# Four-layer graph network and mixture kernel: early row normalisation, a projection inside the drain, and split shared products

## The chip, the cores and the metric

The kernel runs on one core of a Trainium2 chip. The time is the device time of one execution in microseconds (us). An engine is TensorE (PE; its weight loads are listed as PEld), VectorE (DVE), ScalarE (ACT), GpSimd (POOL) or SyncE (SP, which only starts transfers).

## The reference, cut to what matters

Four layers work on 1250 rows of 512 numbers, each adding to `x`:

```
x = x + graph(layernorm(x), edges)        # (rows + sum over 20000 edges) @ W.T, column norm
x = x + experts16(layernorm(x))           # top 4 of 16 experts, 512 -> 256 -> 512
x = x + attention(layernorm(x), edges)    # 8 heads of 64, softmax over the edges of each node
x = x + ffn(layernorm(x))                 # shared 512 -> 1024 -> 512, plus top 2 of 8 experts
...
h = flat @ in_w.T;  h = silu(h[:, :1024]) * h[:, 1024:]
out_shared = h @ shared_out_w.T + shared_out_b
```

## The kernel before, in words

The 1250 rows are ten tiles of 125 (`TP = 125`, `NT = 10`). Each stage is a block in which every engine has its own list of instructions, in the order in which the Python code writes them; semaphores tie the lists together, and at a block's end all engines meet. Nothing reorders the work: an engine runs its list from top to bottom. Five stages follow each other.

**`adjacency_stage`** counts the edges between nodes. They are sorted by destination, and the ten destination tiles are ten "blocks". For each group of 125 edges DVE writes two one-hot matrices (L230, L232) into a ring of six, and PE multiplies them into the bank `pA` (L276). At a block's end ACT copies the counts twice (L323 into XT, L324 into NM), PE transposes the copy (L288) and ACT copies the result into AT (L331, three copies for a block). When the last block is counted, DVE normalises all ten row tiles: `bn_stats` (L349) and `bn_aggr` (L352) for mean and variance, a square root on ACT (L364), a reciprocal (L354) and the scaling into XN (L357). Then it adds the identity to the ten diagonal blocks of AT (L239).

**`graph_stage`** multiplies XN by AT (L562) and goes on from there. Its end already computes the next stage's router products behind each transposed tile.

**`mixture_stage`** sends rows to sixteen experts. Its end, the drain, fetches the results of each row by indirect transfers that POOL issues (L905), adds them on DVE (L999), and for the last of four rounds normalises tile by tile (`NextNorm`): statistics, ACT's square root (L401), the scaled rows XN (L391), four transposes on PE (L418), ACT's copy into XT (L404). `NextNorm` rotates through four PSUM banks. `load_projections` loads the first head's weights WQK and WV meanwhile.

**`attention_stage`** begins with the projections. PE multiplies V for two heads (`project_v`, L1457: ten tiles, 40 products of 128 columns) and Q and K of head 0 (`project_qk`, L1470: spans of 500, 500 and 250 columns) into the bank `score`. POOL scales the Q half of WQK and its bias by -1/8 first (L1232, L1245). ACT reads each span three times into Q and KHIGH (L1374, L1376), DVE computes the remainders (L1272, L1274), and the first scores follow (L1484). An f32 product is two records in the profile; a product of operands in the reduced format `fp32r` is one. Where accuracy matters the kernel splits both operands into a high and a low `fp32r` part and adds three products, high x high, high x low, low x high.

**`feedforward_stage`** runs the routed experts with such split products (L2095), then the shared part. For each of eight chunks `j` of 128 hidden columns (`HC = 8`) `shared_rows(j)` computes both halves by split products (L2067) in three column spans, which the code numbers `m = 3 * j + i`, ACT applies silu (L1959), DVE multiplies (L1862). Chunks 0 and 1 come ahead of the experts, 2 to 7 behind them, with DVE adding the routed results between (L1893). Last come ten output tiles, each eight f32 products of HID by WSHARED (L2114) and one for the biases (L2117), DVE's add (L1907) and the store (L1665):

```
for t in range(NT):
    ...
    for j in range(HC):
        nc.tensor.matmul(bank[2 + t % 4][0:TP, :], HID(j, t * TP, TP), WSHARED[:, j, :], start=j == 0, stop=False)
    ...
    nc.tensor.matmul(bank[2 + t % 4][0:TP, :], CT[:, t * TP:(t + 1) * TP], EB[:, :], start=False, stop=True).then_inc(shared_mm, 1)
```

## Time and profile before

| | us |
|---|---|
| median of 3 runs | 1619.76 |
| lowest, highest | 1614.93, 1622.31 |
| the profiled execution | 1618.82 |
| its span, first to last instruction | 1617.0 |
| PE busy in the span | 1445.3 |
| DVE, ACT, POOL busy | 734.7, 644.2, 352.6 |

The span is what the views of the profile divide up; the execution's own time is 1.8 us longer. By time from the span's start the stages are: counting to 146, its tail to 162, graph to 324, mixture to 616 (its drain from 572), attention to about 1120, feed-forward to the end, its shared output from 1530.

### The profile page before, as it was taken

The numbers are of one execution on the slowest core, as the hardware profiler recorded it, in microseconds if no ns is written. First come the engines' busy times: TensorE is split into PE (matmuls) and PEld (weight loads), VectorE is DVE, ScalarE is ACT, GpSimd is POOL, SyncE is SP. The second block draws the span as 40 slices with busy tenths as digits, with TensorE's granted clock in tenths as the row PEclk, the third lists the DMA queues.
The fourth block names the chain that finished last, engine by engine and source line by source line (L and its number), as shares of the span: only waits on it lengthen the run. The fifth ranks groups of instructions, "written<-read, shape, count | busy, mean of one in ns | idle before, by whom it ended". The sixth has DMA issues, their size and how long they took to land. (4 is left out here: it accounts for less than half of the span.)

```text
span 1617.0 us, 23033 instructions
## 1 busy us (share of the span) xinstructions
PE 1445.3 (89%) x7478; PEld 1086.9 (67%) x7479; DVE 734.7 (45%) x1438; ACT 644.2 (40%) x1118; POOL 352.6 (22%) x339
## 2 busy tenths in 40 slices
PE   5996999869999827999999999986999999989998
PEld 3565455637666615887887887875878788778733
DVE  6998330591000354674675674678521222123300
ACT  0134223435555423775675775763311222221100
POOL 0000000024222663011111121100031454753100
PEclk9998999959999967999999999997999999999999
DMA  3000992126666751243343343352043556653111
GB/s 95 0 1 0 392 409 108 64 97 200 213 206 208 222 156 40 26 61 62 41 62 61 50 58 46 54 135 69 11 129 99 189 176 226 197 178 103 54 32 32
DMA packets 114378, 184.44 MB, mean 114 GB/s; under 512 B 23264, under 2 KB 45792, under 8 KB 114305
## 3 DMA queue, kind: packets, MB, share of 16 engines
q0 software_dynamic: 39952, 72.72, 20.6%
q1 hardware_dynamic: 74333, 110.73, 19.8%
q8 instruction: 47, 0.77, 0.2%
q14 instruction: 26, 0.21, 0.0%
q10 hardware_dynamic: 20, 0.00, 0.0%
HBM read 95.01 MB, written 70.41 MB: 102 GB/s over the span
## 5 line engine op out<-in xcount | busy, mean ns | idle before, releaser
L1238 POOL DMA_DIRECT2D X<-OUTS x70 | 59.3, 848 | 364.9 <-ACT OUTS L1389 299.8
L1302 DVE TENSOR_TENSOR PTL<-turn,PTH 125x1000 fp32r<-125x1000 f32 (+1 forms) x160 | 121.9, 803 | 34.6 <-ACT PTH L1402 34.0
L1281 DVE CUSTOM_DVE_ANT_0 PROB<-score,NM 125x1250 f32<-125x1250 f32 x80 | 116.4, 1455 | 16.0 <-PE score L1484 15.9
L1402 ACT ACTIVATE PTH<-turn 125x1000 fp32r<-125x1000 f32 (+1 forms) x160 | 102.0, 691 | 52.4 <-PE turn L1519 52.1
L276 PE MATMUL pA<-hot_src,hot_dst 125*125 125x500 bf16 (+1 forms) x576 | 113.1, 351 | 10.5 <-DVE hot_src L232 10.5
L999 DVE SCALAR_TENSOR_TENSOR X<-RES,m_WEIGHT,X 125x512 f32<-125x512 f32 x40 | 29.9, 751 | 200.4 <-DMA RES<-m_rows_out,m_INDEX 200.4
L1107 PEld LDWEIGHTS mbank<-SLOTST,W 128*128 128x128 f32 x752 | 91.7, 195 | 42.5 <-issue 41.4
L1519 PE MATMUL turn<-IDENT,PROB 125*125 125x125 f32 x800 | 106.4, 282 | 9.5 <-DVE PTL L1302 8.9
L1381 ACT ACTIVATE PROB<-PROB,TOP 125x1250 f32<-125x1250 f32 x80 | 107.2, 1340 | 14.5 <-DVE TOP L1281 13.9
L1519 PEld LDWEIGHTS turn<-IDENT,PROB 125*125 125x125 f32 x800 | 98.9, 195 | 17.9 <-issue 17.4
L1484 PE MATMUL score<-KHIGH,Q 128*125 128x500 f32 (+1 forms) x240 | 89.6, 373 | 22.8 <-DVE TOP L1281 18.3
L1107 PE MATMUL mbank<-SLOTST,W 128*128 128x128 f32 x752 | 94.9, 281 | 14.9 <-issue 11.1
L232 DVE TENSOR_SCALAR hot_src<-nodes,src_e 125x1250 bf16<-125x1250 f16 x192 | 103.8, 541 | 0.0
L276 PEld LDWEIGHTS pA<-hot_src,hot_dst 125*125 125x125 bf16 x576 | 71.2, 139 | 47.8 <-DVE hot_src L232 23.1
L1508 PE MATMUL message<-PTH,VS 125*128 125x250 f32 x400 | 99.2, 284 | 0.0
L1508 PE MATMUL message<-PTL,VS 125*128 125x250 f32 x400 | 97.5, 281 | 0.0
L562 PE MATMUL gbank<-AT,XN 125*128 125x500 f32 (+1 forms) x240 | 86.4, 523 | 9.3 <-PEq L124 9.3
L1114 PE MATMUL mbank<-W,HID 128*128 128x512 f32 x188 | 89.5, 599 | 2.3 <-ACT HID L1043 2.2
L1876 DVE TENSOR_TENSOR SLOW<-fbank,SHIGH 128x512 fp32r<-128x512 f32 x48 | 33.1, 692 | 125.1 <-ACT SHIGH L1969 125.1
L1484 PE MATMUL score<-KLOW,Q 128*125 128x500 f32 (+1 forms) x240 | 83.5, 363 | 0.0
L562 PEld LDWEIGHTS gbank<-AT,XN 125*128 125x128 f32 x240 | 46.2, 193 | 49.3 <-issue 47.6
L1508 PEld LDWEIGHTS message<-PTH,VS 125*128 125x128 f32 x400 | 76.6, 192 | 3.0
(377 smaller groups left out, 2880.8 us busy)
## 6 DMA issues: line engine op xcount, KB each, us to landing
X<-OUTS POOLq DMA_DIRECT2D x70, 250.0 KB, 4.0
W<-w SPq DMA_DIRECT2D x32, 512.0 KB, 4.5
WRAW<-out_w POOLq DMA_DIRECT2D x16, 1024.0 KB, 7.1
f_rows_in<-BLANK SPq DMA_DIRECT2D x2, 7424.0 KB, 51.1
m_rows_out<-BLANK SPq DMA_DIRECT2D x1, 14080.0 KB, 38.5
SLOTS<-f_rows_in SPq DMA_DIRECT2D x50, 256.0 KB, 2.7
m_rows_out<-OUT SPq DMA_DIRECT2D x47, 256.0 KB, 3.4
f_rows_out<-BLANK SPq DMA_DIRECT2D x1, 6912.0 KB, 44.4
```

The source lines that it names most:

```text
L232: nc.vector.tensor_scalar(hot_src[:, s * N:(s + 1) * N], nodes[:, :], src_e[:, bass.ds(t + s, 1)], None, ALU.is_equal).then_inc(hot_ready, 1)
L276: last = nc.tensor.matmul(blocks5(out), hot_dst[:, s * TP:(s + 1) * TP], five(hot_src[:, s * N + c0:s * N + c0 + w]), start=opening and s ...
L562: last = nc.tensor.matmul(bank[g % 6][:, 0:w], k.XN[:, s, c * 128:(c + 1) * 128], k.AT[:, s, c0:c0 + w], start=s == 0, stop=s == NT - 1)
L1107: last = nc.tensor.matmul(hbank[h][:, 0:HALF_ROWS], W1[p][:, c, h * 128:(h + 1) * 128], SLOTST[:, c, :], start=c == 0, stop=c == DC - 1)
L1114: last = nc.tensor.matmul(ybank[0][:, :], HID[:, h, :], W2[p][:, h, :], start=h == 0, stop=h == HC - 1)
L1281: nc.vector.tensor_tensor_reduce(out=five(PROB[u % 3][:, :]), in0=blocks5(score[0:TP, 0:1280]), in1=five(k.NM[:, u % NT, :]), scale=1.0, s ...
L1302: nc.vector.tensor_tensor(pt_tiles(PTL, u, t0, n), turn_tiles(t0, n), pt_tiles(k.PTH, u, t0, n), ALU.subtract).then_inc(prob_low, 1)
L1381: nc.scalar.activation(PROB[u % 3][:, :], PROB[u % 3][:, :], ACT.Exp, bias=TOP[:, u:u + 1], scale=-1.0, accum_out=DEN[:, u:u + 1]).then_in ...
L1402: nc.scalar.activation(pt_tiles(k.PTH, u, t0, n), turn_tiles(t0, n), ACT.Copy).then_inc(prob_high, 1)
L1484: last = nc.tensor.matmul(blocks5(score[0:TP, col:col + w * 256 // 250]), Q[:, t * TP:(t + 1) * TP], five(K[:, c0:c0 + w]), start=part == ...
L1508: last = nc.tensor.matmul(message[:, 0:2 * TP], VS[:, q, h, :], P[p % 2][:, q, :], start=q == 0 and part == 0, stop=q == NT - 1 and part == 1)
L1519: last = nc.tensor.transpose(turn_tile(t), PROB[u % 3][:, t * TP:(t + 1) * TP], k.IDENT[0:TP, 0:TP])
```

## The change

Three places are edited, each in all engines' lists.

1. **Adjacency.** ACT computes mean, centred squares and standard deviation of the row tiles 0 to 5 (`EARLY = 6`) behind block 0: six copies with a row sum, six squares with a row sum, one square root. DVE computes their reciprocal and shift between blocks 3 and 4, ACT writes their normalised rows behind block 4. DVE keeps tiles 6 to 9 at the end. ACT's last square root moves ahead of its last three copies. The identity goes to the diagonal blocks 0 to 8 on POOL, each as soon as its block is copied; DVE keeps block 9.
2. **Drain of the mixture.** The four PSUM tiles of the attention stage are allocated before the mixture stage. `NextNorm` there rotates through two banks in place of four, and behind each transposed tile PE computes that tile's V products (`project_first`), and behind tiles 3, 7 and 9 the Q and K products of a span. The bias loads and POOL's scaling for head 0 move to the start of the mixture stage. `project_v(0)` and `project_qk(0)` leave the attention stage, whose ACT and DVE read head 0 from the new banks.
3. **Shared output.** The hidden values and the weights WSHARED are split into high and low parts (ACT copies, DVE subtracts), and each output product becomes three `fp32r` products. The output is computed in two parts of four chunks: `shared_out(0)` behind chunk 3, with the bias product, `shared_out(1)` behind chunk 7. DVE adds each part to X. WSHARED is loaded in two halves, and the routed results are added by five per chunk from chunk 4 on, no longer by four from chunk 3 on.

```diff
@@ adjacency_stage, gpsimd
+                for t in range(NT - 1):
+                    pool.wait_ge(turned_copied, 3 * t + 5)
+                    own_neighbour(nc.gpsimd, t)
@@ vector
-                with dve.Fori(0, NT) as b:
+                with dve.Fori(0, 4) as b:
+                    count_block(b)
+                dve.wait_ge(norm.std, 1)
+                nc.vector.reciprocal(k.RSTD[:, 0:EARLY], k.STD[:, 0:EARLY]).then_inc(norm.rstd, 1)
+                dve.wait_ge(norm.rstd, 1)
+                nc.vector.tensor_tensor(SHIFT, MINUS, k.RSTD[:, 0:EARLY], ALU.mult).then_inc(norm.rstd, 1)
+                with dve.Fori(4, NT) as b:
+                    count_block(b)
...
-                normalise_rows_vector(nc, k, dve, k.X, k.XN, norm, step)
+                for t in range(EARLY, NT):
+                    nc.vector.bn_stats(k.STATS[:, t, :], k.X[:, t, :]).then_inc(norm.stats, 1)
...
-                for t in range(NT):
-                    nc.vector.tensor_tensor(k.AT[:, t, t * TP:(t + 1) * TP], k.AT[:, t, t * TP:(t + 1) * TP],
-                                            k.IDENT[0:TP, 0:TP], ALU.add).then_inc(step, 1)
+                own_neighbour(nc.vector, NT - 1)
@@ mixture_stage
-        nextnorm = NextNorm(sem, "a", bank[0:4])
+        nextnorm = NextNorm(sem, "a", bank[3:5])
...
+                pool.wait_ge(k.bias_in, 48)
+                pool.tensor_scalar(k.BQK[0:DK, :], k.BQK[0:DK, :], -SCALE, None, ALU.mult).then_inc(k.scaled, 1)
+                pool.wait_ge(k.wqk_in[0], 16)
+                pool.tensor_scalar(k.WQK[0][:, :, 0:DK], k.WQK[0][:, :, 0:DK], -SCALE, None, ALU.mult).then_inc(k.scaled, 1)
...
-                nextnorm.tensor(nc, k, pe)
+                def project_first(t):
+                    pe.wait_ge(nextnorm.taken, t + 1)
...
+                    i = t // 4
+                    for c in range(DC):
+                        last = nc.tensor.matmul(bank[i][0:TP, 128 * (t % 4):128 * (t % 4 + 1)], k.XT[:, c, t * TP:(t + 1) * TP], k.WV[:, c, :],
+                                                start=c == 0, stop=c == DC - 1)
+                    if t in (3, 7, 9):
+                        last.then_inc(k.v_mm, 1)
+                        c0, w = SPANS[i]
+                        for c in range(DC):
+                            last = nc.tensor.matmul(bank[5 + i][:, 0:w], k.WQK[0][:, c, :], k.XT[:, c, c0:c0 + w], start=c == 0, stop=c == DC - 1)
+                        last.then_inc(k.proj_mm, 1)
+                nextnorm.tensor(nc, k, pe, project_first)
@@ feedforward_stage, tensor
+                def shared_out(part):
+                    pe.wait_ge(shared_low, part + 1)
+                    for t in range(NT):
+                        pe.wait_ge(late_low, 3 * HP * (part + 1) - 6 - 2 + t * TP // 500 if t * TP < 1000 else 3 * HP * (part + 1) - 6)
...
+                        for j in range(HP):
+                            for n, (rows, weights) in enumerate(((HIDHIGH, SHAREDHIGH), (HIDHIGH, SHAREDLOW), (HIDLOW, SHAREDHIGH))):
+                                last = nc.tensor.matmul(bank[2 + t % 4][0:TP, :], rows[:, j, t * TP:(t + 1) * TP], weights[:, j, :],
...
-                for j in range(2, HC):
+                for j in range(2, HP):
                     shared_rows(j)
...
+                shared_out(0)
+                for j in range(HP, HC):
+                    shared_rows(j)
+                shared_out(1)
```

Before chunk 4 PE waits until DVE has added all ten tiles of the first part (`shared_added` at NT).

Where the instructions stand, at two places. First PE at the end of the mixture stage, before: the 40 transposes of ten tiles and, behind the stage's end, the 40 V products.

```order
L418 MATMUL mbank<-IDENT,XN 128x125 x40
...
L1457 MATMUL score<-WV,XT 125x128 x40
```

Now, from the second tile on (the first Q and K span stands behind the V products of tile 3):

```order
L472 MATMUL turn<-IDENT,XN 128x125 [waits edges_turned]
L472 MATMUL turn<-IDENT,XN 128x125 x3
L1183 MATMUL score<-WV,XT 125x128 [waits t_scaled,wv_in,step]
L1183 MATMUL score<-WV,XT 125x128 x3
L472 MATMUL turn<-IDENT,XN 128x125 [waits step,edges_turned]
L472 MATMUL turn<-IDENT,XN 128x125 x3
L1183 MATMUL score<-WV,XT 125x128 [waits step]
L1183 MATMUL score<-WV,XT 125x128 x3
L1189 MATMUL turn<-XT,WQK 128x500 x4
```

The V products moved across the stage's end and stand between the transposes; semaphore names there are those of an earlier stage that used the same numbers.

Second PE at the shared output, before: behind chunk 7, the transposed counts and the first two output tiles.

```order
L2108 MATMUL fbank<-IDENT,f_CUM 8x125 [waits f_hid_done,shared_in,f_bias_in]
L2108 MATMUL fbank<-IDENT,f_CUM 8x125 x7
L2108 MATMUL fy<-IDENT,f_CUM 8x125 x2
L2114 MATMUL fbank<-WSHARED,HIDFIRST 125x512 x2
L2114 MATMUL fbank<-WSHARED,HIDLATE 125x512 x6
L2117 MATMUL fbank<-EB,WRAW 125x512 [waits cnt_copied]
```

Now the same place stands behind chunk 3, and this is one tile of the first part, cut after the second of its four chunks:

```order
L2271 MATMUL fbank<-IDENT,f_CUM 8x125 [waits first_low,f_bias_in]
L2271 MATMUL fbank<-IDENT,f_CUM 8x125 x7
L2271 MATMUL fy<-IDENT,f_CUM 8x125 x2
L2257 MATMUL fbank<-SHAREDHIGH,HIDHIGH 125x512 [waits f_hid_done,late_low,shared_low]
L2257 MATMUL fbank<-SHAREDLOW,HIDHIGH 125x512
L2257 MATMUL fbank<-SHAREDHIGH,HIDLOW 125x512
L2257 MATMUL fbank<-SHAREDHIGH,HIDHIGH 125x512
L2257 MATMUL fbank<-SHAREDLOW,HIDHIGH 125x512
L2257 MATMUL fbank<-SHAREDHIGH,HIDLOW 125x512
```

Eight instructions of a tile (two records each) became 24 instructions of one record, twelve in each part, and the bias product stays in the first part.

## Rows read from the trace of the kernel before

**Rows 1.** Timeline 146 to 162 us: start, duration, engine, line, tiles [idle before <- releaser].
```profile
146.13 6.02 DVE L349 BATCH_NORM_STATS2 STATS<-X 125x6 f32<-125x512 f32 x10
...
150.19 1.22 ACT L324 ACTIVATE NM<-pA 125x1250 f32<-125x1250 f32 x1
...
152.92 1.28 ACT L364 ACT_TABLE_LOAD   x1
...
154.22 0.30 ACT L364 ACTIVATE STD<-MV,EPSC 125x10 f32<-125x10 f32 x1
...
154.80 4.65 DVE L357 TENSOR_SCALAR XN<-X,MV,RSTD 125x512 f32<-125x512 f32 x10
...
159.37 2.07 DVE L239 TENSOR_TENSOR AT<-AT,IDENT 125x125 f32<-125x125 f32 x10
...
161.76 13.76 PE L562 MATMUL gbank<-AT,XN 125*128 125x500 f32 x27 [9.28 <-PEq L124]
```

**Rows 2.** Groups by line and shape, 54 to 146 us (busy, mean ns | idle before).
```profile
L232 DVE TENSOR_SCALAR hot_src<-nodes,src_e 125x1250 bf16<-125x1250 f16 x138 | 74.7, 541 | 0.0
L230 DVE TENSOR_SCALAR hot_dst<-nodes,dst_e 125x125 bf16 x138 | 34.4, 249 | 6.6 <-PE pA L276 6.6
```

**Rows 3.** Timeline: ScalarE after block 1, and one reading with a row sum.
```profile
70.43 1.07 ACT L331 ACTIVATE AT<-pT 125x500 f32 x2 [13.61 <-PE pT L288]
...
172.62 0.59 ACT L512 ACTIVATE XT<-gbank 128x500 f32<-128x500 f32 x1 [18.10 <-PE gbank L562]
...
173.11 0.19 ACT L512 ACTIVATION_READ_ACCUMULATOR XT<-gbank 128x1 f32 x1
```

**Rows 4.** The bias adds of GpSimd: duration min/median/max, first and last start.
```profile
L1248 POOL TENSOR_TENSOR X<-X,BFF x10: 1262/1271/1285, 624.8 to 635.8; 125x512 f32<-125x512 f32 x10
```

**Rows 5.** Timeline of the drain, 595 to 639 us.
```profile
595.37 1.10 PE L418 MATMUL mbank<-IDENT,XN 125*128 125x125 f32 x4 [23.19 <-DVE XN L391]
...
613.25 1.93 PE L418 MATMUL mbank<-IDENT,XN 125*128 125x125 f32 x8 [1.14 <-DVE XN L391]
...
616.12 10.95 PE L1457 MATMUL score<-WV,XT 128*125 128x128 f32 x80 [0.94 <-PEq L822]
...
626.90 8.56 PE L1470 MATMUL score<-XT,WQK 128*128 128x500 f32 x24
...
630.55 0.67 ACT L1374 ACTIVATE Q<-score,BQK 64x500 fp32r<-64x500 f32 x1 [14.74 <-PE score L1470]
...
638.58 0.47 PE L1484 MATMUL score<-KHIGH,Q 128*125 128x500 f32 x1 [3.12 <-DVE KLOW L1274]
```

**Rows 6.** Windows: us, busy (records) by engine, granted clock, DMA share, GB/s.
```profile
612.00:614.00 2.00, 0.86 (x5) 0.76 (x5) 1.74 (x6) 0.77 (x2) 0.00 (x0) 0.50 0.00 0
...
618.00:620.00 2.00, 2.00 (x11) 2.00 (x11) 0.00 (x0) 0.00 (x0) 0.00 (x0) 0.50 0.28 71
...
620.00:622.00 2.00, 2.00 (x20) 2.00 (x19) 0.00 (x0) 0.00 (x0) 0.00 (x0) 0.96 0.64 194
```

**Rows 7.** Groups by line, 628 to 638.6 us: the readings of the first projections.
```profile
L1376 ACT ACTIVATE KHIGH<-score,BQK 64x500 fp32r<-64x500 f32 (+1 forms) x6 | 3.6, 604 | 0.2
...
L1374 ACT ACTIVATE Q<-score,BQK 64x500 fp32r<-64x500 f32 (+1 forms) x3 | 1.8, 603 | 16.0 <-PE score L1470 15.9
```

**Rows 8.** Windows: twelve products of the experts, and one output tile.
```profile
1416.01:1418.85 2.84, 2.84 (x16) 2.30 (x14) 0.69 (x1) 0.60 (x1) 2.84 (x1) 1.00 0.97 382
...
1538.92:1547.04 8.12, 8.12 (x20) 3.22 (x19) 0.69 (x1) 0.00 (x0) 0.00 (x0) 1.00 0.10 32
```

**Rows 9.** Timeline of the shared output, 1529 to 1547 us.
```profile
1529.85 1.01 PE L2108 MATMUL fbank<-IDENT,f_CUM 125*8 125x125 f32 x8 [0.67 <-DVE HIDLATE L1862]
...
1537.88 1.12 PE L2117 MATMUL fbank<-EB,WRAW 9*125 9x512 f32 x2
...
1538.92 1.98 PE L2114 MATMUL fbank<-WSHARED,HIDFIRST 128*125 128x512 f32 x4
...
1547.14 0.69 DVE L1907 TENSOR_TENSOR X<-X,fbank 125x512 f32<-125x512 f32 x1 [7.35 <-PE fbank L2117]
```

More of the change, by code:

```diff
@@ L122, in adjacency_stage, with own_neighbour @@
         norm = norm_semaphores(sem, "g")
+        summed, early_rows, own_added = sem("summed"), sem("early_rows"), sem("own_added")
+        EARLY = 6
+        SUM, MINUS, SQUARE, SHIFT = (k.STATS[:, i, :] for i in range(4))
+        def own_neighbour(engine, t):
+            engine.tensor_tensor(k.AT[:, t, t * TP:(t + 1) * TP], k.AT[:, t, t * TP:(t + 1) * TP],
+                                 k.IDENT[0:TP, 0:TP], ALU.add).then_inc(own_added, 1)
         with nc.Block() as block:
@@ L799, in mixture_stage @@
         D1 = Sorted(nc, k, ctx, "m_", R1, TOP1)
-        bank = [pb(f"mbank{i}", [128, 512], F32) for i in range(8)]
+        bank = [k.score[:, 512 * i:512 * (i + 1)] for i in range(3)] + [k.turn[:, 512 * i:512 * (i + 1)] for i in range(3)] + [k.message[:, :], k.ff[:, :]]
         ybank, tbank, hbank = bank[0:4], bank[4:6], bank[6:8]
-        nextnorm = NextNorm(sem, "a", bank[0:4])
+        nextnorm = NextNorm(sem, "a", bank[3:5])
         w_ready = [sem(f"w_ready{p}") for p in range(2)]
@@ L1180, in attention_stage, with projected @@
         turn_tile = lambda t: turn[0:TP, 512 * (t // 4) + TP * (t % 4):512 * (t // 4) + TP * (t % 4 + 1)]
+        def projected(g, i, half, w):
+            bank = (turn[:, 1024:1536], message, ff)[i] if g == 0 else score[:, 512 * i:512 * (i + 1)]
+            return bank[half, 0:w]
         def turn_tiles(t0, n):
@@ L1373, in qk_first @@
                         act.wait_ge(proj_mm, 3 * g + i + 1)
-                        nc.scalar.activation(Q[UP, c0:c0 + w], score[UP, 512 * i:512 * i + w], ACT.Identity, bias=BQK[UP, g:g + 1]).then_inc(qk_high, 1)
+                        nc.scalar.activation(Q[UP, c0:c0 + w], projected(g, i, UP, w), ACT.Identity, bias=BQK[UP, g:g + 1]).then_inc(qk_high, 1)
                         for half in (DOWN, UP):
-                            nc.scalar.activation(KHIGH[half, c0:c0 + w], score[DOWN, 512 * i:512 * i + w], ACT.Identity,
+                            nc.scalar.activation(KHIGH[half, c0:c0 + w], projected(g, i, DOWN, w), ACT.Identity,
                                                  bias=BQK[DOWN, g:g + 1]).then_inc(qk_high, 1)
@@ L1616, in feedforward_stage, with place @@
         woutv = d["out_w"].rearrange("e (j p) f -> e p j f", p=128)
+        def place(m):
+            return (ER + m) % 3 if m < 6 else 1 + m % 2 if m < 3 * HP else m % 3
         def end(engine, e):
@@ L1984, in _, with late_rows, split_weights @@
                     nc.scalar.activation(OUT[:, bass.ds(g % 2, 1), :], Y[:, bass.ds(g % 2, 1), :], ACT.Copy).then_inc(y_copied, 1)
+                def late_rows(j):
+                    for i, (c0, w) in enumerate(SPANS):
+                        m = 3 * j + i
+                        act.wait_ge(in_mm, 2 * m + 1)
+                        if m < 8:
+                            act.wait_ge(hid_done, m - 1)
+                        else:
+                            act.wait_ge(late_low, m - 7)
+                        nc.scalar.activation(SILU[m % 2][:, 0:w], bank[2 * place(m)][:, 0:w], ACT.Silu).then_inc(silu_done, 1)
+                        act.wait_ge(hid_done, m + 1)
+                        nc.scalar.activation(HIDHIGH[:, j % HP, c0:c0 + w], SILU[m % 2][:, 0:w], ACT.Copy).then_inc(late_high, 1)
+                def split_weights(part):
+                    act.wait_ge(shared_in, 16 * (part + 1))
+                    if part:
+                        act.wait_ge(shared_mm, NT)
+                    nc.scalar.activation(SHAREDHIGH[:, :, :], WSHARED[:, :, :], ACT.Copy).then_inc(shared_high, 1)
                 chunk_high(2)
+                act.wait_ge(hid_done, 6)
+                for j in range(2):
+                    nc.scalar.activation(HIDHIGH[:, j, :], HIDFIRST[:, j, :], ACT.Copy).then_inc(first_high, 1)
                 for j in range(2, HC):
```

212 lines of the change are left out of this document (143 added, 69 removed).

## The prediction

> **What bounds the kernel now.** I took the stretches that the change touches one by one, each by its timeline, since what matters is which wait ends last there; the windows give the clock, and the groups by line what an operation costs. Three stretches stand on the path from end to end.
>
> The tail of the counting: DVE starts its statistics at 146.13 and ends the identity adds at 161.44, and PE begins the next stage at 161.76 [rows 1]. Between lie a table load and a square root, which come only when ACT is through with its copies, ten scalings of 4.65 us together and ten adds of 2.07. PE sits idle for the last 9.28 us.
>
> The drain of the mixture: DVE sets the pace, for the transposes of tile 0 start at 595.37 and those of tile 8 at 613.25 [rows 5], 2.235 us a tile, and PE is busy for about half of it [rows 6]. Behind it PE works alone: 80 records of V for 10.95 us from 616.12, 24 of Q and K for 8.56, and at 638.58 the first score [rows 5]. ACT waits 14.74 us for PE there.
>
> The shared output: ten tiles of 8.12 us back to back, PE always busy, DVE 0.69 and ACT nothing of each [rows 8]. It is bound by PE's product time alone.
>
> **Part 1, the counting.** Four tiles are left for DVE behind it. ACT's last counts end at 150.19 + 1.22 = 151.4; its square root (0.30) now follows at once and needs no table load, since ACT has the table from its early square root. The reciprocal is done 0.3 later (at 151.95), four scalings of 0.465 and one add of 0.21 end at 154.05 [rows 1]. ACT's last copies move 0.3 us later, to about 153.2, still ahead of that. PE starts 0.3 behind, at 154.35 in place of 161.76: 7.4 us.
>
> What is new on DVE between blocks 3 and 4 are a reciprocal, a product of six numbers and two waits for its own results, about 0.4 us. DVE bounds the counting (109 us of overlapping work in 92, idle only 6.6 [rows 2]), so I count them in full. A POOL add takes 0.31 us if it scales with the row (1.271 for 512 columns [rows 4], 125 here), 1.27 at most. Eight fall beside the counting, each behind the third copy of a block, shortly before DVE waits for PE anyway, 0.7 us a block end (6.6 over nine [rows 2]); I count 0.3 us in all. ACT's early batch is hidden: with a row sum an operation of this width takes 0.59 + 0.19 [rows 3], twelve 9.4, with a table load (1.28 [rows 1]) and two small ones 11.2 us, and ACT is idle for 13.61 us before it turns block 0 [rows 3]. Were the batch longer, a copy would be late first, not PE. The six scalings behind block 4 take 3.6 us, and PE needs ACT again only six edge groups into the next block, 6 x 0.54 = 3.2 us [rows 2] and a set of transposes later; a few tenths at worst. Part 1 gives 7.4 - 0.7 = **6.7 us**. Bounds: 9, if nothing is lost and PE keeps its clock over the shorter pause, and 3, if the adds cost DVE about half of their upper price.
>
> **Part 2, the drain.** Per tile PE has four transposes and eight V records. At the granted clock of 1.00 (2.4 GHz) a V record takes 0.11 us: 20 records stood in the 4 us up to 620, where it was 0.50, and the other 60 in the 6.8 behind it [rows 5, 6]. So V of a tile takes 0.9 us at 2.4 GHz and 1.6 at 1.2. The transposes take 0.9 at 1.2 GHz (eight in 1.93 [rows 5]), and I take half of that at 2.4. The clock stayed at 1.2 GHz under the transposes alone and rose at 620, 4 us after V had filled PE [rows 6]. Now 0.9 + 1.6 = 2.5 us is more than the pace of 2.235, so PE is full from 598.5 on, and I let the clock rise at 603. From there the list adds up: tile 4's transposes end at 605.0, V of tile 3 at 605.9, and the first span of Q and K (8 of the 24 records, 3.4 of the 8.56 us) at 609.3. From there PE is behind DVE and runs through: five more tiles of transposes (2.3), six of V (5.4), the spans of 500 and 250 columns (3.4 and 1.7), which ends at 622.0. The two banks hold nothing up, as ACT copies a tile while PE works on V.
>
> The attention stage opens 0.3 later. ACT's nine readings take 1.8 + 3.6 = 5.4 us [rows 7], DVE's last two remainders and their signals 1.3, and the first score comes at 629.1 in place of 638.58: 9.4 us. But PE now sits idle for 7 us there, before for 3.12 [rows 5], so the clock will be low when the scores start. A unit of scores is two records for each of 1250 columns, 1.15 us at the pitch found below; at 1.2 GHz that is 1.15 more, call it 1.2. POOL's bias adds to X (ten of 1.27) now run beside the first units; they are wanted a head later. Part 2 gives **8.2 us**. Bounds: 10 and 4, the latter if the clock rises 4 us later or the longer pause costs two or three units more. Three transfers on SP and two instructions on POOL move to the start of the mixture, where POOL has nothing to do before the places are known, and their data is asked for 250 us later.
>
> **Part 3, the output.** A tile is now sixteen records and a bias product that takes 1.04 until the next tile (1537.88 to 1538.92 [rows 9]), so the sixteen take 7.08 of the 8.12. Split products of the same shape stand in the experts: twelve records of 512 columns in 2.84 us [rows 8], of which the first 0.1 is the end of earlier transposes; I take 2.75, or 0.229 a record. Ten tiles then take 10 x (2.75 + 1.04) + 10 x 2.75 = 65.4 us in place of 81.2: 15.8. PE waits no longer 0.67 us for the last hidden values [rows 9], and newly waits before chunk 4 until the last tile of the first part is added: 0.69 [rows 9] and two signals, 1.0. The rest of the splitting lies beside PE's chunks of 2 x 12 x 0.229 x 1250 / 512 = 13.4 us. At 0.69 per 512 columns [rows 9] DVE has per chunk 1.4 for the input weights, 3.4 for product and remainder, 3.5 for five routed adds, and in one chunk 2.8 for the output weights: 11.1 at most; ACT has less. Two column spans are always in flight, so that DVE may lag by a span. What follows the last product, an add and a store, stays as it was. Part 3 gives 15.8 + 0.67 - 1.0 = **15.4 us**, bounds 16.5 and 12.5 (a stall of 1 us at each of three joints).
>
> **The sum.** 6.7 + 8.2 + 15.4 = 30.3 us. Against the profiled execution, 1618.82 (the span of 1617.0 and 1.8 around it), that is 1588.5. The median of the runs shown is 0.9 higher, so I predict 1589.5.
>
> **The rivals.** *POOL holds up DVE in the counting.* Each identity add stops DVE's one-hot writes for its whole length, and the idle at block ends does not absorb it: 8 x 0.31 = 2.5 us up to 8 x 1.27 = 10, which gives 1592 to 1599. For it speaks that L232 writes 1250 numbers in 0.541 us [rows 2] where an f32 add of 512 takes 0.69 [rows 9], a faster mode, and that DVE is the bound; against it that the adds fall ahead of DVE's own waits. No POOL operation stands beside these writes in the trace. By the Trainium skill's page "SBUF — State Buffer", section "Who interferes with whom", a VectorE operation in a two-port mode and a GpSimd operation exclude each other for a whole instruction. By that rule this rival holds.
>
> *The clock stays at 1.2 GHz through the drain*, as PE's list has small waits between tiles. Then ten times 2.5 us and twice 8.56 end at 637.5, the first score comes at 644.6, 6 us later than before where I have 8.2 earlier: 1604. Against it is that 2.5 us exceed the pace.
>
> *The attention stage gives half of part 2 back*, because the longer pause keeps the clock low for several units: 1594.
>
> *Slower than before: the split products do not run at the experts' pace.* Their weight loads, 2.30 us of PEld in 2.84 [rows 8] and some 0.19 each, hide behind 0.229 us of streaming with little to spare. Were they open, 240 records would cost 45 us more and the kernel take 1634. This decides from a pitch of 0.355 us on (0.229 + 30.3 / 240). Against it stand the experts, the same shapes at full pace.
>
> **How the numbers follow.** The forecast gets 0.77, the held-up DVE 0.10, attention 0.05, the low clock 0.05, the slower case 0.02, and 0.01 a change that leaves the time as it was. The range goes from the best bounds (9 + 10 + 16.5 = 35.5: 1584, and 3 for the scatter of the runs) to middling ones (4 + 4 + 12.5: 1599, and 2 for scatter), and has the first and third rival in it: 1581 to 1601. A measurement here tells some 0.5%, 8 us, from no change: faster by more than that 0.95, within it 0.02, slower 0.03.
>
> **What would show it.** Right: DVE's last one-hot write near 146.8 and PE's first product with AT near 154.5; V products at a clock of 1.00 from about 603, and PE waiting 7 us for the first score; twelve records of the output in 2.75 us in both parts, with one pause of 1 us before chunk 4. Wrong: one-hot writes longer than 0.541 us, a clock of 0.50 to the end of the drain, weight loads that leave PE idle in the output, or PE waiting in chunks 2 to 7 for the split of hidden values. A time above 1601 would mean that one of these holds.

## The result, and the profile after

The changed kernel takes 1591.75 us (median of four runs, 1589.09 to 1594.13), against 1618.1 for the kernel before (four runs, 1614.93 to 1622.31): a ratio of 0.9835, 95% interval 0.9805 to 0.9865. The forecast was 1589.5 in a range of 1581 to 1601. It is faster, by 26 us or 1.6%, and the interval leaves out 1. The profiled execution took 1594.13, its span 24.7 us less than the span of before.

The page of the changed kernel, span, TensorE's busy time, and the granted clock in 40 slices:

```profile
span 1592.3 us, 23303 instructions
...
PE 1429.9 (90%) x7558; PEld 1099.6 (69%) x7559; DVE 752.6 (47%) x1445; ACT 673.2 (42%) x1172; POOL 359.9 (23%) x348
...
PEclk9999999959999968999999999998999999999999
```

The page's totals say little: PE is busy for 15.4 us less, and the rest is waiting that went. So I cut both executions at the same instructions and took the differences of the starts that the timelines give (us; a positive last column is time won):

| stretch | before | after | won |
|---|---|---|---|
| start of the program to the first one-hot write | 19.67 | 20.43 | -0.76 |
| counting: first to last one-hot write | 126.55 | 127.84 | -1.29 |
| tail: to PE's first product with AT | 15.54 | 8.06 | 7.48 |
| graph stage and mixture, to the drain's first transpose | 433.61 | 434.41 | -0.80 |
| drain, to the first score | 43.21 | 34.20 | 9.01 |
| first score to the second unit's mask | 5.50 | 7.12 | -1.62 |
| the other units, to the first product of the experts | 642.09 | 643.12 | -1.03 |
| routed experts, to chunk 2 | 157.83 | 157.59 | 0.24 |
| chunks 2 and 3 | 30.09 | 27.54 | 2.55 |
| the rest, to the end of the last product | 137.90 | 126.95 | 10.95 |
| last addition and stores | 5.05 | 5.07 | -0.02 |

The tail of the counting, from the timeline (start, duration, engine and line, tiles, in brackets the idle time before and its releaser); these rows answer to [rows 1]:

```profile
148.19 2.46 DVE L261 BATCH_NORM_STATS2 STATS<-X 125x6 f32<-125x512 f32 x4
...
152.24 1.22 ACT L356 ACTIVATE NM<-pA 125x1250 f32<-125x1250 f32 x1
...
153.34 0.31 ACT L396 ACTIVATE STD<-MV,EPSC 125x4 f32<-125x4 f32 x1
...
153.89 1.92 DVE L269 TENSOR_SCALAR XN<-X,MV,RSTD 125x512 f32<-125x512 f32 x4
...
155.72 0.28 DVE L130 TENSOR_TENSOR AT<-AT,IDENT 125x125 f32<-125x125 f32 x1
...
156.33 1.17 PE L616 MATMUL gbank<-AT,XN 125*128 125x500 f32 x1 [1.61 <-PEq L133]
```

Statistics, square root, scalings and one addition follow each other as foreseen, with no table load between, and PE waits 1.61 us in place of 9.28. But the chain begins at 148.19, where it began at 146.13 before; the prediction had allowed 0.7 us for this, and it is 2.06, of which 0.76 is a later start of the whole counting.

The drain, the opening of the attention stage, and the windows around it (columns as in [rows 6]):

```profile
590.74 1.10 PE L472 MATMUL turn<-IDENT,XN 125*128 125x125 f32 x4 [23.78 <-DVE XN L445]
...
615.57 1.85 PE L1189 MATMUL ff<-XT,WQK 128*128 128x250 f32 x8
...
618.11 0.67 ACT L1448 ACTIVATE Q<-turn,BQK 64x500 fp32r<-64x500 f32 x1 [3.56 <-PEq L876]
619.28 12.31 POOL L1322 TENSOR_TENSOR X<-X,BFF 125x512 f32<-125x512 f32 x10
...
624.94 0.75 PE L1559 MATMUL score<-KHIGH,Q 128*125 128x500 f32 x1 [7.51 <-DVE KLOW L1348]
...
627.39 1.46 DVE L1355 CUSTOM_DVE_ANT_0 PROB<-score,NM 125x1250 f32<-125x1250 f32 x1 [2.56 <-PE score L1559]
```

```profile
598.00:600.00 2.00, 2.00 (x17) 1.84 (x17) 1.90 (x6) 0.77 (x2) 0.00 (x0) 0.91 0.34 123
...
620.00:622.00 2.00, 0.00 (x0) 0.00 (x0) 1.48 (x2) 1.92 (x4) 2.00 (x3) 1.00 0.91 280
622.00:624.00 2.00, 0.00 (x0) 0.00 (x0) 1.62 (x3) 1.91 (x5) 2.00 (x2) 0.57 0.10 30
```

PE's list ends at 617.4. The forecast had 622.0, in a drain that starts 4.6 us later (its first transpose at 595.37, here at 590.74), so that step came out to the tenth. The clock is back at 2.4 GHz within the window from 598 (0.91 over it), after the first V products had filled PE; 603 was foreseen, which is 598.4 by this drain's start. It then falls in the 7.51 us in which PE waits for the first score, a record of which takes 0.75 where it took 0.47 [rows 5].

The shared output, first tile of the first part, the joint before chunk 4, and the last record:

```profile
1461.30 0.48 PE L2257 MATMUL fbank<-SHAREDHIGH,HIDHIGH 128*125 128x512 f32 x1
1461.62 0.40 PE L2257 MATMUL fbank<-SHAREDLOW,HIDHIGH 128*125 128x512 f32 x1
1461.85 0.40 PE L2257 MATMUL fbank<-SHAREDHIGH,HIDLOW 128*125 128x512 f32 x1
...
1463.93 0.40 PE L2257 MATMUL fbank<-SHAREDHIGH,HIDLOW 128*125 128x512 f32 x1
1464.26 1.12 PE L2262 MATMUL fbank<-EB,WRAW 9*125 9x512 f32 x2
1465.31 0.49 PE L2257 MATMUL fbank<-SHAREDHIGH,HIDHIGH 128*125 128x512 f32 x1
...
1502.52 1.68 PE L2212 MATMUL fbank<-XHIGH,WINHIGH 128*128 128x500 f32 x4 [0.87 <-DVE X L2003]
...
1586.87 0.39 PE L2257 MATMUL fbank<-SHAREDHIGH,HIDLOW 128*125 128x512 f32 x1
```

The split records follow each other at 0.23 us, so their weight loads are hidden. A tile of the first part takes 4.01 to 4.04, though, where 2.75 + 1.04 = 3.79 was foreseen: the record after the bias product and the one before it each take 0.33 to the next start, not 0.23.

### The profile page after: what moved, and what is told of

Same layout as the page of the kernel before. It is cut to its first block and busy times, and to the rows that moved or that the text cites. A ratio compares the mean times of both kernels' runs of the same rounds, so it can differ in the third digit from the quotient of the medians.

```text
span 1592.3 us, 23303 instructions
## 1 busy us (share of the span) xinstructions
PE 1429.9 (90%) x7558; PEld 1099.6 (69%) x7559; DVE 752.6 (47%) x1445; ACT 673.2 (42%) x1172; POOL 359.9 (23%) x348
## 5 line engine op out<-in xcount | busy, mean ns | idle before, releaser
L1172 PE MATMUL score<-W,HID 128*128 128x512 f32 x188 | 89.4, 598 | 2.6 <-ACT HID L1101 2.5
L2083 ACT ACTIVATE SHIGH<-fbank 128x512 fp32r<-128x512 f32 x48 | 28.6, 599 | 119.4 <-PE fbank L2225 119.4
L1583 PEld LDWEIGHTS message<-PTL,VS 125*128 125x128 f32 x400 | 76.9, 192 | 2.9
L1165 PEld LDWEIGHTS message<-SLOTST,W 128*128 128x128 f32 x376 | 48.9, 194 | 42.2 <-issue 41.1
```

The lines of the kernel that those rows point to most:

```text
L1583: last = nc.tensor.matmul(message[:, 0:2 * TP], VS[:, q, h, :], P[p % 2][:, q, :], start=q == 0 and part == 0, stop=q == NT - 1 and part == 1)
```

## The experiments

Each ratio is to runs of the kernel before on the same chip. Where a kernel ran only once, its trace is what counts, cut at the same instructions as above; all times of experiments within the text are such stretches. The whole times of these single runs lie between 1588.1 and 1597.9 us (`pool_adds_x4` 1594.3, `adds_on_vector` 1597.9, `shift_on_gpsimd` 1588.1, `early_chunk4` 1592.8, `kept_clock` 1591.5, `filled_chunk2` 1593.2). Four or five runs of one kernel differ by 5 to 11 us, so none of these six shows a gain or a loss of the whole kernel.

### One part at a time

In `only_counting` the function `adjacency_stage` is that of the changed kernel and all else that of before, in `only_output` the same holds for `feedforward_stage`, and in `only_drain` for the mixture and attention stages with their shared tiles.

> Part 1 alone. Theory (the parts add up): the graph stage's first product starts near 156.3, 5.4 us before the 161.76 of the kernel before, and 5.1 remain once its clock has risen; about 1613 us in all, ratio 0.997. DVE ends its one-hots 1.7 to 2.1 us later than before. Rival (later stages take it back, since the clock of the stages behind is granted at other moments): the start is 5.4 us earlier, but the whole run is within 2 us of the kernel before.

> Part 2 alone. Theory: the first score comes at 629.6 (638.58 less 9.0), the second mask of the attention stage 7.4 us earlier than the 644.08 of before, because the scores start at a granted clock of 0.50; 1610.7 us in all, ratio 0.9955. Rival (the shift of part 1 had helped or hurt the drain through the clock): the gain at the first score is off from 9.0 by over 1 us.

> Part 3 alone. Theory: from the end of chunk 3 to the last product 126.95 us in place of 137.90, a gain of 10.95, with tiles of 4.03 us in the first part and 2.79 in the second; about 1607 us in all, ratio 0.993. If the low clock at the start of chunk 2 (2.5 us, there before, gone after the change) hangs on part 3, the run is near 1604.6; if it hangs on when the stretch begins, chunk 2 starts slowly as before. Rival (the output loses to the DMA of the stores, which now come every 2.79 us): less than 10 us from the end of chunk 3 to the end of the span.

| | median us | ratio (95%) | its own stretch |
|---|---|---|---|
| only_counting | 1609.2 | 0.9950 (0.9932 to 0.9968) | counting 127.85, tail 8.05 |
| only_drain | 1609.5 | 0.9950 (0.9931 to 0.9968) | drain to first score 33.90, to second mask 41.32 |
| only_output | 1606.5 | 0.9944 (0.9928 to 0.9961) | chunk 3 to last product 125.40 |

Against 1616.7 for the kernel before they win 7.5, 7.2 and 10.2 us, together 24.9, and each part does in its own stretch what it does in the full change. The parts add up. (`only_counting` was expected to win 5.1 in the end; its own stretches give 6.2, and its four runs differ by 9.8 us.) (The counting of `only_counting` ends 2.6 us later than before, of which 1.3 is a later start of the program's first write.) `only_output` says one thing more: its output stretch is 125.40 and not 126.95. The difference stands in chunk 4, which takes 13.8 us there and 15.36 in the profile of the changed kernel, behind the same pause of PE. The rival that the stores come too fast falls: the stretch is 12.5 us shorter than the 137.90 of before, where that rival allowed less than 10.

### The counting: what lies on DVE

> The changed kernel with three more additions of the same shape (identity plus identity into a scratch tile) on GpSimd behind each of its nine identity additions, so 24 more beside the counting. Theory (each GpSimd addition holds one DVE operation for 0.20 us, as eight one-hot writes of 0.42 to 0.48 in place of 0.248 show): the counting ends 24 x 0.2 = 4.8 us later than 148.2, near 153, with 32 lengthened DVE operations. Rival (they are absorbed ahead of DVE's waits at block ends, as the prediction had it): the counting ends within 1 us of 148.2, DVE operations lengthened or not.

```diff
                     own_neighbour(nc.gpsimd, t)
+                    for again in range(3):
...
+                        pool.tensor_tensor(SCRATCH[:, :], k.IDENT[0:TP, 0:TP], k.IDENT[0:TP, 0:TP], ALU.add).then_inc(scratched, 1)
```

First what a GpSimd addition does in the changed kernel, where a one-hot write of this form takes 0.25 us else:

```profile
88.16 0.87 POOL L130 TENSOR_TENSOR AT<-AT,IDENT 125x125 f32<-125x125 f32 x1 [11.32 <-ACT AT L363]
...
88.66 0.42 DVE L245 TENSOR_SCALAR hot_dst<-nodes,dst_e 125x125 bf16 x1
```

then the quadruple additions, in the trace of `pool_adds_x4`:

```profile
102.69 0.87 POOL L132 TENSOR_TENSOR AT<-AT,IDENT 125x125 f32<-125x125 f32 x1 [11.36 <-ACT AT L369]
...
103.19 0.42 DVE L251 TENSOR_SCALAR hot_dst<-nodes,dst_e 125x125 bf16 x1
103.52 2.40 POOL L174 TENSOR_TENSOR SCRATCH<-IDENT 125x125 f32<-125x125 f32 x3
103.99 0.41 DVE L251 TENSOR_SCALAR hot_dst<-nodes,dst_e 125x125 bf16 x1
104.77 0.41 DVE L251 TENSOR_SCALAR hot_dst<-nodes,dst_e 125x125 bf16 x1
```

In the changed kernel one DVE write is held per addition, eight in all, and the addition itself takes 0.70 to 0.92 where it took 0.45 with no one-hot write beside it. By the Trainium skill's page "SBUF — State Buffer", section "Who interferes with whom", a VectorE operation in a two-port mode and a GpSimd operation exclude each other for a whole instruction. The trace agrees in that each of the two lengthens the other; that these writes are in such a mode no run here shows. Yet 24 more additions made the counting only 1.3 us longer (129.14 in place of 127.84), not 4.8. The trace has 26 lengthened writes beside 32 additions, together 4.5 us over their usual time, while DVE's gaps, the one between blocks 3 and 4 among them, shrank from 6.4 to 4.8 us in all. Both theories got half: the holds are real, and most of them are absorbed, so that one costs 0.05 us.

> The changed kernel with all ten identity additions on DVE behind the scalings, none on GpSimd. Theory (the 1.62 us by which GpSimd holds eight one-hot writes disappear in DVE's gaps at the block ends, which are time of its own sequencer reading the table): the counting ends within 0.3 us of the 148.27 of the changed kernel, with no lengthened write and the gaps at block ends back at 1.0; the first product with AT starts nine additions of 0.207, so 1.9 us, later than 156.33, near 158.2. Rival (each hold is time lost): the counting ends at 146.6 and the first product starts near 156.6.

The GpSimd loop is gone and `own_neighbour(nc.vector, t)` runs for all ten tiles. No write is lengthened, the counting takes 127.42, 0.42 less than in the changed kernel, and the tail 9.96 in place of 8.06. So the eight additions cost 0.4 us on GpSimd and would cost 1.9 in the tail. The place that the change gives them is right, and the term of 0.3 us was nearly so. The other 0.9 us of the longer counting (127.42 against 126.55) come from what is new on DVE itself.

> The changed kernel with the product SHIFT (mean by reciprocal, six numbers a row) on GpSimd, so that DVE issues only the reciprocal between blocks 3 and 4. Theory (the product's wait for the reciprocal stops DVE's sequencer from reading the next block's table beside the one-hot writes, which costs 2.7 us where other block ends cost 1.0): that gap falls to 1.0 to 1.3, the counting ends 1.4 to 1.7 us before 148.27, the first product with AT 156.33 less as much, 154.8. Rival (the gap is a price of the new code there, whoever waits): the gap stays above 2.3 and the end at 148.2.

```diff
+                    if t == 2:
+                        pool.wait_ge(norm.rstd, 1)
+                        pool.tensor_tensor(SHIFT, MINUS, k.RSTD[:, 0:EARLY], ALU.mult).then_inc(shift_done, 1)
...
-                dve.wait_ge(norm.rstd, 1)
-                nc.vector.tensor_tensor(SHIFT, MINUS, k.RSTD[:, 0:EARLY], ALU.mult).then_inc(norm.rstd, 1)
```

Here GpSimd writes SHIFT, and DVE neither waits for its own reciprocal nor multiplies. DVE between blocks 3 and 4 in the changed kernel, and below it in this one:

```profile
93.16 0.18 DVE L253 RECIPROCAL RSTD<-STD 125x6 f32<-125x6 f32 x1
93.37 0.17 DVE L255 TENSOR_TENSOR STATS<-STATS,RSTD 125x6 f32<-125x6 f32 x1
95.93 0.26 DVE L245 TENSOR_SCALAR hot_dst<-nodes,dst_e 125x125 bf16 x1 [2.40 <-issue]
```

```profile
92.96 0.17 DVE L257 RECIPROCAL RSTD<-STD 125x6 f32<-125x6 f32 x1
93.75 0.26 DVE L249 TENSOR_SCALAR hot_dst<-nodes,dst_e 125x125 bf16 x1 [0.62 <-PE pA L310]
```

The gap falls from 2.40 to 0.62 us and the counting takes 126.31, 1.5 less. The trace's register instructions, which no view counts as busy, tell what the gap was. (The sequencer is what goes through an engine's list and issues its instructions.) At the start of each block DVE's sequencer reads three numbers of the block's table, 0.30 us each, and works on them, 2.2 us in all. Elsewhere it does so while one-hot writes that it has already issued still run, and about 1.0 us of it shows. The product waits for the reciprocal of its own engine; in the changed kernel the first table read starts at 93.57, right behind the product, and none of it is covered. Without the product the last read starts at 92.82, before the reciprocal has run (92.96). By the Trainium skill's page "Perfetto Trace Analysis", section "DVE / Act Engine Instruction (TENSOR_ADD, Activation, etc)", the sequencer goes on once an instruction stands in the queue; the trace agrees for one waiting reciprocal, and shows that it did not go past the product, whose wait held it until 93.38.

That also corrects how I read [rows 2]. The 6.6 us of idle time at block ends are marked as waits for PE, but they are mostly these reads: in the kernel before, the work on the reads of one block ends at 81.38, and DVE's next write starts at 81.58, behind a gap of 1.03. That explains why the held writes cost so little, since a write that ends later covers more of the reading; it is an argument from the shrinking gaps, which no run tests by itself.

### The opening of the attention stage

> The changed kernel with six f32 products of 512 columns into a bank of the attention stage that is free there, on PE between the last span of Q and K and the first score, where it sits idle for 7.5 us; their result is used by nothing. Theory (the second mask is only 7.4 us earlier than before where the first score is 9.0, because the scores start at a granted clock of 0.50): with PE busy there for 6 us the clock is 1.00 at the first score; from the first transpose of the drain to the first score 34.2 us as in the changed kernel, to the second mask 39.7 in place of 41.32. Rival (GpSimd's bias additions beside DVE, not the clock, slow the first units): the clock is 1.00 and the second mask comes 41.3 after the first transpose. Second rival (the products end too late and delay the first score): over 34.5 to the first score.

```diff
                     if t == 0:
+                        if g == 0:
+                            for again in range(6):
+                                nc.tensor.matmul(turn[:, 0:512], k.XT[:, 0, 0:128], k.XT[:, 1, 0:512], start=True, stop=True)
                         pe.wait_ge(qk_high, 9 * g + 9)
```

The timeline of `kept_clock`, and a window of it:

```profile
614.77 5.39 PE L1551 MATMUL turn<-XT 128*128 128x512 f32 x12 [0.33 <-PEq L876]
621.96 0.47 PE L1562 MATMUL score<-KHIGH,Q 128*125 128x500 f32 x1 [1.80 <-issue]
...
623.38 1.46 DVE L1355 CUSTOM_DVE_ANT_0 PROB<-score,NM 125x1250 f32<-125x1250 f32 x1 [1.53 <-PE score L1562]
...
627.85 1.45 DVE L1355 CUSTOM_DVE_ANT_0 PROB<-score,NM 125x1250 f32<-125x1250 f32 x1
```

```profile
622.00:624.00 2.00, 1.34 (x6) 0.96 (x6) 0.62 (x1) 0.07 (x1) 2.00 (x3) 1.00 0.04 8
```

With the clock at 1.00 the first mask comes 1.42 us behind the first score, as before (1.40), and not 2.45. The second mask stands 40.13 behind the drain's first transpose in place of 41.32. So the clock's share of the 1.62 lost there is 1.05 at the first mask and 1.2 in all, the price that the prediction gave it. The other 0.4 stays although the clock is up, and the rows show where. The second mask follows directly on one subtraction of DVE, here in the kernel before, the changed one, and `kept_clock`:

```profile
643.47 0.69 DVE L1309 TENSOR_TENSOR WFFL<-WFF,WFFH 128x512 fp32r<-128x512 f32 x1 [2.02 <-ACT WFFH L1408]
```

```profile
630.88 1.26 DVE L1383 TENSOR_TENSOR WFFL<-WFF,WFFH 128x512 fp32r<-128x512 f32 x1 [2.02 <-ACT WFFH L1482]
```

```profile
626.87 1.06 DVE L1383 TENSOR_TENSOR WFFL<-WFF,WFFH 128x512 fp32r<-128x512 f32 x1 [2.02 <-ACT WFFH L1482]
```

It takes 0.69 us with no GpSimd work beside it, and 1.26 and 1.06 beside GpSimd's bias additions (and, in the changed kernel, the scaling of weights behind them), which run there only since the change. That GpSimd is the cause is not shown by a run without these additions, but the 0.37 to 0.57 us by which this one subtraction is longer are what the clock leaves over.

### The output

> The changed kernel with the wait for all ten additions of the first part moved from chunk 4's first column span to its second (the first span uses banks 0 and 1, which only the counts held). Theory: PE's 0.87 us before chunk 4 is gone, and with it the low clock behind it, which makes chunk 4 15.36 us long in place of 13.8; from the end of chunk 3 to the last product 124.5 in place of 126.95. Rival (the clock falls there anyway, or the wait moves to the second span): chunk 4 takes 15.4, or PE idles 0.8 ahead of its second span; 126.1 or more.

```diff
-                            pe.wait_ge(shared_added, NT)
+                            if m > 3 * HP:
+                                pe.wait_ge(shared_added, NT)
```

PE has no pause before chunk 4, chunk 4 takes 13.84, and the stretch to the last product 124.49, as expected. Only the pause is shown to be won, 0.9 us against the 125.40 of a kernel whose clock stays up: chunk 4 also takes 13.80 in six of the nine other profiles that have the pause, so this one doesn't show that the edit keeps the clock. In its one run (1592.8) chunk 2 was slow, 15.36: see below.

> The changed kernel with the bias product (counts by biases, f32, two records) replaced by one fp32r record that holds all three split products on 73 partitions, in the second part. Theory (the f32 bias product costs 1.04, and 0.10 more on either side where f32 and fp32r meet, 1.24 in all): a tile takes twelve records of 0.2325 in the first part (2.79) and thirteen in the second (3.02), in place of 4.03 and 2.79; 10.1 us less from the end of chunk 3 to the last product, 116.9 in place of 126.95, and the kernel near 1582, ratio 0.978. Rival (the bias product costs its time whatever its type, through its own weight load and operands): 3.8 or more for a tile of the second part, gain under 2.5. Second rival (ACT's five and DVE's four further copies are late): PE idles ahead of tile 0 or chunk 4 by over 1 us.

```diff
-                            last = nc.tensor.matmul(bank[2 + t % 4][0:TP, :], CT[:, t * TP:(t + 1) * TP], EB[:, :], start=False, stop=True)
+                        if part == 1:
+                            last = nc.tensor.matmul(bank[2 + t % 4][0:TP, :], CTS[0:73, t * TP:(t + 1) * TP], EBS[0:73, :], start=False, stop=True)
```

CTS and EBS hold high and low parts of counts and biases on partitions 0, 32 and 64, written by ACT (eight small copies) and DVE (four), with zeros between. The end of one tile and the start of the next in the second part, and the joint before chunk 4:

```profile
1546.97 0.40 PE L2273 MATMUL fbank<-SHAREDHIGH,HIDLOW 128*125 128x512 f32 x1
1547.20 0.40 PE L2276 MATMUL fbank<-EBS,CTS 73*125 73x512 f32 x1
1547.44 0.39 PE L2273 MATMUL fbank<-SHAREDHIGH,HIDHIGH 128*125 128x512 f32 x1
```

```profile
1489.41 1.16 PE L2228 MATMUL fbank<-XHIGH,WINHIGH 128*128 128x500 f32 x4 [0.87 <-DVE X L2008]
```

The bias record costs 0.24 us and its neighbours nothing more, though chunk 3 takes 13.96 in place of 13.73. The stretch takes 115.49: against the 125.40 that it takes when the clock stays up that is 9.9 of the 10.1 us expected. The median is 1582.3, the ratio 0.9779 (0.9743 to 0.9815). So the bias product did cost 1.24 us a tile.

The theory puts 0.2 of this down to the change of type, and the rows contradict it. The edit changes two things, the type and the number of rows, 9 before and 73 now. In the kernel before, every product of the output is f32, and the extra time stands there too:

```profile
1530.91 1.88 PE L2114 MATMUL fbank<-WSHARED,HIDFIRST 128*125 128x512 f32 x4
1532.63 5.31 PE L2114 MATMUL fbank<-WSHARED,HIDLATE 128*125 128x512 f32 x12
...
1537.87 0.29 PEld L2117 LDWEIGHTS fbank<-EB,WRAW 9*125 9x125 f32 x2 [0.76 <-issue]
```

Four records take 1.72 us to the next start here, but 1.82 in the next tile, where they stand behind a bias product (1538.92 to 1540.74). The single records of this tile are 0.43 us apart, the last one ahead of the bias product 0.52, the two of the bias product 0.53 and 0.52. And where f32 follows fp32r with 125 and 128 rows, nothing is added: in the attention stage of the kernel before, the last fp32r record takes the same 0.11 to 0.12 us to the next start as those ahead of it, and the eight f32 records behind it run at their 0.42:

```profile
679.63 0.28 PE L1508 MATMUL message<-PTL,VS 125*128 125x250 f32 x1
679.74 3.52 PE L1470 MATMUL score<-XT,WQK 128*128 128x500 f32 x8
```

So the 0.1 on either side comes with the nine-row product, in both kernels. Its weight load starts only together with it (1537.87), while those of full rows start with the record before. By these figures an f32 product with full rows would cost 2 x 0.43 = 0.86 us, an estimate; then 0.4 of the 1.24 hang on the nine rows and 0.6 on the type. Nine rows in fp32r were not tried.

### Chunk 2, which nobody touched

> The changed kernel with twelve fp32r products of 512 columns into a free bank on PE ahead of chunk 2, in the 3.42 us that it waits there in every kernel; their result is used by nothing. Theory (chunk 2 takes 13.8, 15.35 or 16.4 us from kernel to kernel, as the clock is not lowered, or lowered for 3.4 or 6.8 us, behind the same pause, which is chance and no part of the change): with PE busy 2.8 of the 3.4 us chunk 2 takes 13.8 and starts as late behind the last expert product as before. Rival (the clock falls through the pauses of the last experts, not this one): 15.3 or more.

```diff
+                pe.wait_ge(hid_done, 6)
+                for again in range(12):
+                    nc.tensor.matmul(bank[2][:, :], XHIGH[:, 0, 0:128], XHIGH[:, 1, 0:512], start=True, stop=True)
                 for j in range(2, HP):
```

Chunk 2 takes 13.81, 15.34 to 15.38, or 16.3 to 16.5 us in the kernels without this edit: 16.36 before, 13.81 after, 16.4 in `only_counting`, 15.34 in `only_drain`, 16.48 in `only_output`. It is not the edits that decide: `after_again`, the very kernel of after, has 15.38. Its arithmetic and the 3.42 us of waiting ahead of it are the same in all. The granted clock was 0.50 in its first microseconds in the kernel before and 1.00 after. With PE kept busy it took 13.81 here and in the kernel below. Two profiles at that length are suggestive, no more, since two of twelve others had it by themselves.

### All of it together

> The changed kernel with five edits at once: the product SHIFT on GpSimd, chunk 4's wait at its second span, the bias in one fp32r record, and PE kept busy ahead of the first score and of chunk 2. Theory (the edits lie at different places and add up): 1.5 + 0.9 to 2.5 + 9.9 + 1.6 + up to 2.6 us, 14 to 18 less than the changed kernel, so 1574 to 1578 and a ratio of 0.972 to 0.976 to the kernel before; the counting takes 126.3 us, the end of chunk 3 to the last product 114.6, chunk 2 13.8. Rival (what is won is lost again behind it, where the clock is lowered at other moments, in the tail of the attention stage above all): under 10 us less than the changed kernel run beside it.

> The changed kernel once more, beside the others. Theory: ratio 0.9835 within 0.001, some 1591; its own profile again has the counting in 127.85 us, 34.2 from the first transpose of the drain to the first score, 125.4 or 126.95 from the end of chunk 3 to the last product, as the clock stays or falls ahead of chunk 4. Rival (the first comparison was fortunate by the scatter of the kernel before): ratio 0.986 or more.

| | median us | ratio (95%) |
|---|---|---|
| combined | 1579.65 | 0.9754 (0.9730 to 0.9777) |
| after_again | 1592.42 | 0.9844 (0.9831 to 0.9858) |

Against 1618.5 for the kernel before, the combined kernel is 12.8 us faster than the changed one. That is less than the 14 to 18 expected. Its counting takes 126.0, its second mask stands at 40.14, chunk 2 takes 13.81, and the output 114.39, so each edit did its part. But chunk 3 takes 15.55 in place of 13.73, for a new wait:

```profile
1449.97 1.06 ACT L2056 ACTIVATE WINHIGH<-WIN 128x1024 fp32r<-128x1024 f32 x1 [6.74 <-DMA WIN<-in_w]
...
1452.21 0.67 DVE L2004 TENSOR_TENSOR SILU<-SILU,fbank 128x500 f32<-128x500 f32 x1
...
1452.93 0.50 PE L2234 MATMUL fbank<-XHIGH,WINHIGH 128*128 128x250 f32 x2 [1.57 <-DVE SILU L2004]
```

Chunk 4's weights are asked for at the end of chunk 2, here at 1440.47, and ACT could read them 9.5 us later; in the changed kernel it was 6.45 us (1446.78 to 1453.23). GpSimd's gathers still ran for 6 us of it here, and for 0.4 us there, which is the likely reason but was not tried. ACT's readings of chunk 3 stand behind the split of these weights in its list. `after_again` bears out the first comparison.

## Why the prediction was right, and where it was not

**Part 1** was put at 7.4 less 0.7. The tail gave 7.48. The counting became longer by 1.3 in place of 0.7: the additions at 0.3 measured 0.4, and "about 0.4 us" for what is new on DVE between blocks 3 and 4 was the step that failed, as it measured 0.9. It counted instructions and two waits, and not what DVE's own sequencer does beside the writes. Removing the product alone gave 1.5 back, which leaves the counting 0.2 shorter than in the kernel before. The part is worth 6.2 by its stretches, where 6.7 stood.

**Part 2** was put at 9.4 less 1.2. The stretch to the first score gave 9.0 (9.3 in `only_drain`), and the opening took 1.6 of it back, 1.2 by the clock: 7.4, where 8.2 stood. The other 0.4 is a term that the prediction left out: it says of GpSimd's bias additions that they "now run beside the first units; they are wanted a head later", and gives them no price. A subtraction of DVE beside them took 1.06 to 1.26 us in place of 0.69. The two forecasts on the clock, that it rises under the mixed list and is down at the first score, both held.

**Part 3** is where the sum was off: 15.4 foreseen, 12.5 measured when the clock stays up, 10.95 in the profile after. Two steps of it failed. The first is "a bias product that takes 1.04 until the next tile", with 7.08 left for the sixteen records. The record ahead of the bias product and the one behind it are each 0.1 longer than the rest, in the kernel before as in the changed one, so the bias product costs 1.24 and sixteen records at full pace take 6.87. The new tile keeps this 0.2, and the prediction's 2.75 + 1.04 leaves it out: 2.0 us over ten tiles. And the records run at 0.2325 and not 0.229, 0.8 over 240. Together 2.8. The step before it held: of the twelve records in [rows 8] the first 0.1 is indeed the end of earlier transposes, as the first record starts only 0.03 behind the last transpose, where the transposes stand 0.11 apart. The second is "1.0" for the pause before chunk 4: 0.87 was the pause, but PE had no cover behind it, and in the profile after the clock fell there for 1.55 more. In `only_output`, `bias_one_record`, `kept_clock`, `adds_on_vector`, `filled_chunk2` and `after_again` it did not fall, in `pool_adds_x4` and `shift_on_gpsimd` it did. As `after_again` is the same kernel, this is chance from one execution to the next.

**The sum.** By their stretches the parts give 6.2 + 7.4 + 10.95 = 24.5 of the 30.3, and the profile's span shows 24.7, as what lies outside them nearly cancels: 2.55 won in chunk 2 by the clock, 2.4 lost in the program's start, the two stages behind the counting, the attention units and the experts. The forecast of the median was 2.3 us off with a sum that was 5.6 too high. The difference is luck: the profile after is the slowest of its four runs, 2.4 above their median, and the forecast had added 0.9 for the median of before. Between the medians the gain is 26.4, and 30.3 was foreseen.

**The rivals.** *POOL holds up DVE*: the mechanism is there, in every addition, at 0.2 us of a write; its price of 2.5 to 10 us is not, as the holds are absorbed. It was rightly a rival and not the forecast, though not for the reason given, DVE's waits for PE. *The low clock through the drain*, *half of part 2 given back* and *exposed weight loads* did not come: the pitch is 0.2325 against the 0.355 from which the last decided.

## What to carry to other kernels

When an engine that reads loop bounds or addresses from memory gets an instruction that waits for its own last result, count the register work that loses its cover, not the instruction; it stands in the trace and in no busy time. When a product over few rows stands among full ones, look at the records ahead of it and behind it too: nine rows in f32 cost 1.24 us here in place of some 0.86, and stacked into one fp32r record over 73 rows 0.24. Work that moves beside that of another engine deserves a price as well, however late its result is wanted. A short pause of TensorE can cost more behind it than it lasts (0.87 us, then 1.55 in three of nine profiles), so where a new wait is added before a long run of products, move it past the first of them if the banks allow.

## What was unexpected of the hardware

- The same stretch, unchanged and behind the same 3.42 us pause, took 13.81, 15.4 or 16.4 us from kernel to kernel, and 13.81 and 15.38 in two executions of the same one, by the granted clock alone. The attention units between the second mask and the experts took 641.3 to 645.7 us in fourteen kernels that hardly differ there. Such stretches bring some 5 us of chance into any comparison of two profiles of this kernel.
- A GpSimd addition of 125 x 125 took 0.45 us with no one-hot write beside it and 0.70 to 0.92 beside them, while the write behind it took 0.42 to 0.48 in place of 0.25.
- A DVE gap that the profile puts down to PE (0.96 to 1.03 us at five block ends of the kernel before) was in large part the engine's own sequencer: it went from 1.0 to 0.7 when held writes covered more of it.
- An f32 product over nine rows lengthened the record ahead of it and the one behind it by 0.1 us each, next to f32 and to fp32r records alike, while f32 records behind fp32r ones cost nothing extra where both had full rows.
